# Twelve expert tiles normalised by twos instead of fours, each step one slot behind the last

## The chip, the cores and the metric

The kernel runs on one core of a Trainium2 chip. The time is the device time of one execution in microseconds (us), and the number for a kernel is the median of its runs. The engines are TensorE (PE), VectorE (DVE), ScalarE (ACT), GpSimd (POOL) and SyncE (SP); each works through its own list of instructions in order and waits on semaphores for the others.

## The reference, cut to what matters

There are 4096 tokens of 256 numbers. Attention comes first, then a layer norm, then a feed-forward layer in which each token uses one of eight experts (a 256 x 256 matrix and a bias), then a second layer norm.

```
x = _layernorm(x + _L0_attn_ref(x, ...), axis=-1)
x = _layernorm(x + _L0_ffn_ref(x, tile_sigs, W, b), axis=-1)

# inside _L0_ffn_ref
scores = jnp.einsum('bsd,td->bst', x, jnp.sign(tile_sigs))
idx = jnp.argmax(scores, axis=-1)
all_out = jnp.einsum('bsd,tde->bste', x, W) + b[None, None]
out = jnp.take_along_axis(all_out, idx[:, :, None, None], axis=2)

# _layernorm(x): (x - mean) / sqrt(var + 1e-5), over the 256 numbers of a token
```

## The kernel before, in words

Tokens are worked on in 32 tiles of 128, in 16 pairs. After attention and the first norm a tile's tokens get a row number by expert, and POOL scatters the tile to a buffer in device memory with an indirect DMA (`scatter_x1`, L495); I call these scatters t0 to t31. The buffer is then read back as up to 39 expert tiles, each of which holds tokens of one expert (`xs`, loaded by SP at L429). For each expert tile n, in this order: PE transposes it (`expert_transposes`, L1104), ACT saves the transpose (`save_xsT`, L581, and at the end of a group the token numbers `xs_id`, L584), PE multiplies by the expert's matrix (`expert_products`, L1117), DVE adds the bias (`add_bias`, L868) and takes the statistics (L879) and, for a whole group at once, the moments (L884), ACT makes the reciprocal deviations for the group with Ln and Exp (L590, L592), DVE the shifts (`expert_shifts`, L874), ACT normalises each tile (`normalise_expert`, L599, which writes `o_sb`), and POOL scatters it to the output (`scatter_out`, L504); I call these scatters o0 to o38. The identity is added to the experts' matrices beforehand, so the product already holds x + expert(x).

Order is written out by hand. Every engine runs the same loop over slots `S`, and in each slot does what the slot functions put there. Engines aren't kept in step by the slots; the slots only fix the order within an engine. A pair p of attention tiles starts at slot 4p + 20 and its steps follow at fixed distances: `contexts` (PE) at +1 and +3, `divide` (DVE) at +4, `add_tokens` at +5, statistics and moments at +6, shifts at +7, the norm's two tiles (ACT) at +8, `token_transposes` (PE) at +9, `save_x1T` (ACT) at +10, `scores` (PE) at +11, and at the end of a group of tiles `route` (DVE) at +12, `ranks` (PE) at +13, `place` (DVE, which gives the row numbers) at +14, and from +15 on the group's scatters, one a slot. The last pair, 15, starts at slot 80.

The first 12 expert tiles are "paced": tile n is transposed at slot 72 + 2n, between the last attention pairs. The others follow one a slot from slot 96. A tile's product, bias and statistics come 2, 3 and 4 slots after its transposes; a group's deviations and shifts 5 slots after the transposes of its last tile, and its normalisations and output scatters from 6 slots after them on. Groups are of four tiles.

Expert tiles can only be loaded once the scatters that fill them have landed: tiles 0 to 7 need t0 to t15, 8 to 15 need t23, 16 to 19 need t27, and 20 to 38 need t31. Which rows a tile takes comes from a table that DVE works out (`tables`, L793 and following). For the last part SP also stores filler rows behind each expert's last row, eight DMAs (L416), for which it waits on the counts (`pads_ready`, L799). SP's loop does this in order: the loads of 16 to 19, the eight filler stores, four reads of the row table (L407), then the load of tile 20. A load of a group of four waits until `xs_id` of the tiles that had the same eight places before is saved, so tile 16 waits for that of tile 11:

```
                    if n >= XS_RING and n % GROUP == 0:

                        sp.wait_ge(xs_id_saved, n // GROUP - XS_RING // GROUP + 1)
```

POOL's loop takes in each slot first the scatters of `x1` and then those of the output:

```
                for t in scatters.get(S, ()):
                    scatter_x1(t)
                for n in norms_c.get(S, ()):
                    scatter_out(n)
```

Of the kernel before, what the change touches and what calls it, by code (L numbers as in the profile page):

```python
# [64 lines left out]
EXPERT_TILES = 39  # L65
GROUP = 4
CUT_GROUP = [max(g for g in range(len(GROUP_SIZES)) if GROUP_FIRST[g] < c) for c in CUTS]
EARLY_SLOT = 72
PACED = 12
# [3 lines left out]
def c_slot(n):  # L73
    return EARLY_SLOT + 2 * n if n < PACED else EARLY_SLOT + 2 * PACED + n - PACED


def group_of(n):
    return range(n - n % GROUP, min(n - n % GROUP + GROUP, EXPERT_TILES))


def ends_group(n):
    return n == group_of(n)[-1]
# [3 lines left out]
    return slice(group_of(n)[0], group_of(n)[-1] + 1)  # L86


NORM_SLOTS = []
for _n in range(EXPERT_TILES):  # L90
    _slot = c_slot(group_of(_n)[-1]) + 6 + (_n % GROUP) * (2 if _n < PACED - GROUP else 1)
    NORM_SLOTS.append(max([_slot] + [other + 1 for other in NORM_SLOTS[-1:]]))


def norm_slot(n):
    return NORM_SLOTS[n]


def at(slot_of, count, lag=0):
    out = {}  # L100
    for i in range(count):
        out.setdefault(slot_of(i) + lag, []).append(i)
    return out


def build(nc, x, xT, Wq, Wk, WfqT, WfkT, WvT, bq, bk, bv, bfq, bfk, sigsT, W, b, out):
# [17 lines left out]
    XT_RING, X_RING, E_RING, ET_RING, Y_RING, XS_RING = 4, 16, 4, 11, 8, 8  # L124
# [3 lines left out]
    with ExitStack() as ctx:  # L128
# [171 lines left out]
        xs_loaded, xs_id_saved = sems("xs_loaded", XS_RING), sem("xs_id_saved")  # L300
# [52 lines left out]
        pairs = at(pair_slot, PAIRS)  # L353
        groups = at(group_slot, len(GROUP_SIZES))
        gs, kvs = at(g_slot, NT), at(kv_slot, BATCHES)
        tiles_c, norms_c = at(c_slot, EXPERT_TILES), at(norm_slot, EXPERT_TILES)
        cut_at = {group_slot(g): k for k, g in enumerate(CUT_GROUP)}

        def scatter_slot(t):
# [9 lines left out]
        def _(sp):  # L369
# [40 lines left out]
            for k, (first_n, count) in enumerate(zip(PHASE_FIRST, ROW_TILES)):  # L410
                last = k == len(CUTS) - 1
                if last:
                    sp.wait_ge(pads_ready, 1)
                    for e in range(X):
                        end = sp.value_load(pad_tab[0:1, e:e + 1], min_val=0, max_val=FILL)  # L415
                        sp.dma_start(rows[bass.ds(end, P), :], filler[:, :]).then_inc(pads_stored, 16)  # L416
                sp.wait_ge(row_tab_ready, k + 1)
                for n in range(first_n, first_n + count):
                    if n % GROUP == 0:
                        start = first_rows(n, GROUP)  # L420
                    if n == first_n:
                        sp.wait_ge(rows_stored[k], 16 * (CUTS[k] - (CUTS[k - 1] if k else 0)))
                        if last:
                            sp.wait_ge(pads_stored, 16 * X)
                            sp.wait_ge(fill_stored, 16)
                    if n >= XS_RING and n % GROUP == 0:

                        sp.wait_ge(xs_id_saved, n // GROUP - XS_RING // GROUP + 1)
                    sp.dma_start(xs[:, n % XS_RING, :], rows[bass.ds(start[n % GROUP], P), :]  # L429
                                 ).then_inc(xs_loaded[n % XS_RING], 16)  # L430
            for slot in range(Y_RING):
# [4 lines left out]
        def _(pool):  # L436
# [62 lines left out]

            def scatter_out(n):  # L500

                pool.wait_ge(xs_id_saved, n // GROUP + 1)
                pool.wait_ge(f_normed, n + 1)
                pool.indirect_dma_start(  # L504
                    out=out, out_offset=bass.IndirectOffsetOnAxis(ap=xs_id[:, n:n + 1], axis=0),
                    in_=o_sb[:, n % Y_RING, :], in_offset=None, bounds_check=last_token,
                    oob_is_err=False).then_inc(out_stored[n % Y_RING], 16)
# [13 lines left out]
        def _(act):  # L521
# [64 lines left out]

            def expert_deviations(n):
                cols = group_cols(n)
                act.wait_ge(f_mv, n // GROUP + 1)
                act.activation(c_lnv[:, cols], c_mv[:, cols, 1], ACT.Ln, bias=eps[:, 0:1]).then_inc(f_lnv, 1)  # L590
                act.wait_ge(f_lnv, n // GROUP + 1)
                act.activation(c_rstd[:, cols], c_lnv[:, cols], ACT.Exp, scale=-0.5).then_inc(f_rstd, 1)  # L592

            def normalise_expert(n):
                slot = n % Y_RING
                act.wait_ge(f_nmr, n // GROUP + 1)
                if n >= Y_RING:
                    act.wait_ge(out_stored[slot], 16 * (n // Y_RING))
                act.activation(o_sb[:, slot, :], yc[:, slot, :], ACT.Identity, scale=c_rstd[:, n:n + 1],  # L599
                               bias=c_nmr[:, n:n + 1]).then_inc(f_normed, 1)  # L600

            act.wait_ge(consts_v, 7)
            for S in range(SLOTS):
                for p in pairs.get(S - 7, ()):
                    deviations(p)
                for t in fronts.get(S - 1, ()):
                    scale_keys(t)
                for t in fronts.get(S - 3, ()):
                    save_eT(t)
                for p in pairs.get(S - 10, ()):  # L610
                    save_x1T(p)
                for b in kvs.get(S + 1, ()):
                    save_gT(b)
                for p in pairs.get(S - 8, ()):
                    normalise(2 * p)
                    normalise(2 * p + 1)
                for t in fronts.get(S, ()):
                    key_exponents(t)
                    query_exponents(t)
                for n in tiles_c.get(S - 1, ()):  # L620
                    save_xsT(n)
                for n in tiles_c.get(S - 5, ()):
                    if ends_group(n):
                        expert_deviations(n)
                for n in norms_c.get(S, ()):
                    normalise_expert(n)
# [4 lines left out]
        def _(dve):  # L631
# [238 lines left out]

            def expert_shifts(n):
                cols = group_cols(n)
                dve.wait_ge(f_rstd, n // GROUP + 1)
                dve.scalar_tensor_tensor(out=c_nmr[:, cols], in0=c_mv[:, cols, 0], scalar=-1.0,  # L874
                                         in1=c_rstd[:, cols], op0=ALU.mult, op1=ALU.mult).then_inc(f_nmr, 1)

# [22 lines left out]
            for S in range(SLOTS):  # L899
# [44 lines left out]
                    for _ in table:  # L944
                        pass

                for n in tiles_c.get(S - 3, ()):
                    if starts_word(n):
                        word = load_experts(dve, n)
                    add_bias(n, word)  # L950
                for n in tiles_c.get(S - 4, ()):
                    expert_statistics(n)
                    if ends_group(n):
                        expert_moments(n)
                for n in tiles_c.get(S - 5, ()):
                    if ends_group(n):
                        expert_shifts(n)

# [2 lines left out]
        def _(pe):  # L961
# [171 lines left out]
            for S in range(SLOTS):  # L1133
# [20 lines left out]
                for n in tiles_c.get(S, ()):  # L1154
                    if n == 0:
                        pe.wait_ge(w_ready, 2)
                    expert_transposes(n)
                for n in tiles_c.get(S - 2, ()):
                    if starts_word(n):
                        word = load_experts(pe, n)  # L1160
                    expert_products(n, word)
# [28 lines left out]
```

## Time and profile before

| what | value |
|---|---|
| median of 3 runs | 227.49 us (225.86 to 230.69) |
| the profiled execution | 227.29 us, of which the span is 225.6 us |
| mean granted TensorE clock | 0.926 of full speed |
| PE busy | 187.6 us (83%) |
| DVE busy | 154.2 us (68%) |
| ACT busy | 125.2 us (56%) |
| POOL busy | 102.2 us (45%) |

The span goes from the first to the last instruction of the profiled execution; the time has 1.7 us more that lie around it. Times in rows are counted from the span's start. Busy shares are means over stages with different limits.

### The profile page before, as it was taken

Reading aid. Unit: us, or ns where it says so; the run is one execution under the profiler, and the core shown is the slowest. Engines: PE = TensorE matmul, PEld = TensorE weight load, DVE = VectorE, ACT = ScalarE, POOL = GpSimd, SP = SyncE. Lnnn points to the kernel's source line nnn. Section 1 sums busy time; section 2 is a strip of 40 time slices with the busy share of each in tenths; the row PEclk is TensorE's granted clock in tenths of the full one; section 3 lists DMA queues with packets and bytes.
Section 4 is the critical chain, followed back from the end, with each engine's and each line's share of the span. In section 5 each row is a group of like instructions: output and inputs, shape, how many; then the busy total and the mean of one; then the engine's idle time right before and its main releaser. Section 6 shows DMA issues by size and latency. Waiting matters only on the chain.

```text
span 225.6 us, 4528 instructions
## 1 busy us (share of the span) xinstructions
PE 187.6 (83%) x1068; PEld 157.1 (70%) x1068; DVE 154.2 (68%) x647; ACT 125.2 (56%) x353; POOL 102.2 (45%) x133
## 2 busy tenths in 40 slices
PE   6589999999998999999999589986986699993000
PEld 2467888888896888899898589775865478882000
DVE  0457666688889889789887885999885527776000
ACT  2016657457673775865786444455643447887200
POOL 6001331222354324765717143436677635777760
PEclk9999999999999999999999957999697969999555
DMA  4961449500630501613301172115666675732210
GB/s 123 353 224 48 142 129 349 174 0 3 247 128 3 186 0 46 242 55 97 135 1 51 54 199 84 51 49 168 180 195 249 190 214 147 220 122 74 87 42 0
DMA packets 21225, 28.56 MB, mean 127 GB/s; under 512 B 3117, under 2 KB 16942, under 8 KB 21072
## 3 DMA queue, kind: packets, MB, share of 16 engines
q1 hardware_dynamic: 17168, 19.34, 27.3%
q0 software_dynamic: 3456, 8.66, 10.5%
q10 hardware_dynamic: 576, 0.26, 0.6%
q8 instruction: 10, 0.16, 0.3%
q14 instruction: 15, 0.12, 0.2%
HBM read 18.52 MB, written 10.65 MB: 129 GB/s over the span
## 4 chain that ended last, share of the span: by engine, by line
PE 59%; DVE 11%; issue 8%; DMA 6%; SPq 5%; POOL 4%; ACT 3%; DVEq 1%; POOLq 1%; ACTq 0%
PE bank L990 20%; PE bank L1006 13%; PE pair_banks L1040 6%; POOL out L504 4%; PE bank L1117 4%; PE bank L1065 4%; DMA xT_sb<-in_xT 3%; PE bank L1030 3%; PE bank L1050 3%; PE pair_banks L1117 2%; PE bank L1017 2%; SPq L415 2%; DVE ctxn L717 2%; DMA xs<-routed_rows 1%; SPq L416 1%
## 5 line engine op out<-in xcount | busy, mean ns | idle before, releaser
L990 PE MATMUL bank<-wkq,xTs 128*128 128x512 f32 (+1 forms) x198 | 52.3, 400 | 2.5 <-DVE wkq L643 1.5
L504 POOL DMA_INDIRECT out<-o_sb,xs_id x39 | 37.9, 972 | 22.6 <-ACT o_sb L599 15.2
L495 POOL DMA_INDIRECT routed_rows<-x,row_of x32 | 32.6, 1020 | 20.7 <-DVE row_of L779 12.6
L488 POOL TENSOR_TENSOR esum<-esum,ekn 128x256 f32<-128x256 f32 x24 | 20.1, 837 | 48.2 <-ACT ekn L539 48.2
L1117 PE MATMUL bank<-w_sb,xsT 128*128 x128 | 37.2, 418 | 4.7 <-DVE yc L868 2.7
L990 PEld LDWEIGHTS bank<-wkq,xTs 128*128 128x128 f32 x198 | 34.1, 189 | 8.8 <-DVE wkq L643 1.9
L567 ACT ACTIVATE ek<-neg_s,neg_max 128x256 f32<-128x256 f32 x32 | 16.3, 509 | 41.5 <-DVE neg_max L679 41.5
L1006 PE MATMUL bank<-ekn,x_sb 128*128 128x256 f32 x128 | 32.6, 380 | 0.5 <-ACT ekn L539 0.3
L1117 PEld LDWEIGHTS bank<-w_sb,xsT 128*128 128x128 f32 x128 | 23.9, 208 | 8.9 <-issue 6.7
L1006 PEld LDWEIGHTS bank<-ekn,x_sb 128*128 128x128 f32 x128 | 23.8, 189 | 5.4 <-issue 1.2
L1040 PE MATMUL pair_banks<-kvd,eT_sb 128*128 128x136 f32 x128 | 21.6, 294 | 3.7 <-DVE ctxn L717 2.8
L599 ACT ACTIVATE o_sb<-yc,c_nmr,c_rstd 128x256 f32<-128x256 f32 x39 | 22.9, 597 | 2.4 <-DMA out<-o_sb,xs_id 1.3
L868 DVE TENSOR_TENSOR yc<-bank,bias_sb 128x256 f32<-128x256 f32 x32 | 13.5, 423 | 12.6 <-PE bank L1117 10.3
L1040 PEld LDWEIGHTS pair_banks<-kvd,eT_sb 128*128 128x128 f32 x128 | 18.1, 199 | 5.3 <-issue 5.1
L679 DVE CUSTOM_DVE_ANT_0 neg_s<-bank,bk_row 128x256 f32<-128x256 f32 x32 | 13.5, 421 | 10.1 <-PE bank L990 9.8
L562 ACT ACTIVATE x<-y,nmr,rstd 128x256 f32<-128x256 f32 x32 | 17.5, 594 | 1.4 <-DVE nmr L740 1.4
L574 ACT ACTIVATE eq<-neg_s,neg_max 128x256 f32<-128x256 f32 x32 | 15.8, 494 | 3.9 <-DVE neg_max L679 3.9
L1065 PEld LDWEIGHTS bank<-sign,x1T 128*128 128x128 f32 x128 | 16.7, 202 | 0.9 <-ACT x1T L552 0.4
L1065 PE MATMUL bank<-sign,x1T 128*128 128x8 f32 x128 | 16.3, 254 | 0.2 <-ACT x1T L552 0.2
L879 DVE BATCH_NORM_STATS2 c_stats<-yc 128x6 f32<-128x256 f32 x39 | 16.1, 416 | 0.0
L539 ACT ACTIVATE ekn<-ek,rz 128x256 f32<-128x256 f32 x32 | 15.8, 494 | 0.0
L581 ACT COPY xsT<-bank 128x256 f32<-128x256 f32 x32 | 11.5, 360 | 6.8 <-PE bank L1104 6.7
(124 smaller groups left out, 318.9 us busy)
## 6 DMA issues: line engine op xcount, KB each, us to landing
xs<-routed_rows SPq DMA_DIRECT2D x39, 132.0 KB, 2.3
xT_sb<-in_xT SPq DMA_DIRECT2D x8, 512.0 KB, 4.5
x_sb<-in_x SPq DMA_DIRECT2D x8, 512.0 KB, 5.0
w_sb<-in_W SPq DMA_DIRECT2D x2, 1024.0 KB, 9.1
routed_rows<-filler SPq DMA_DIRECT2D x8, 132.0 KB
bias_sb<-in_b SPq DMA_DIRECT2D x1, 1024.0 KB, 7.1
out<-o_sb,xs_id POOLq DMA_INDIRECT x39, 2.5
routed_rows<-x,row_of POOLq DMA_INDIRECT x32, 2.6
```

Source lines behind the costliest of these rows:

```text
L488: pool.tensor_tensor(esum[:, b % 2, :], first_in, ekn[:, t % E_RING, :], ALU.add).then_inc(esum_ready, 1)
L495: pool.indirect_dma_start(out=rows, out_offset=bass.IndirectOffsetOnAxis(ap=row_of[:, t:t + 1], axis=0), in_=x1[:, t, :], in_offset=None, ...
L504: pool.indirect_dma_start(out=out, out_offset=bass.IndirectOffsetOnAxis(ap=xs_id[:, n:n + 1], axis=0), in_=o_sb[:, n % Y_RING, :], in_offs ...
L562: act.activation(x1[:, t, 0:E], y[:, t % Y_RING, :], ACT.Identity, scale=rstd[:, t:t + 1], bias=nmr[:, t:t + 1]).then_inc(x1_ready, 1)
L567: act.activation(ek[:, t % 2, :], neg_s[:, t % 3, 0, :], ACT.Exp, scale=-1.0, bias=neg_max[:, t % 3, 0:1], accum_out=zsum[:, t % 2:t % 2 + ...
L599: act.activation(o_sb[:, slot, :], yc[:, slot, :], ACT.Identity, scale=c_rstd[:, n:n + 1], bias=c_nmr[:, n:n + 1]).then_inc(f_normed, 1)
L879: dve.bn_stats(c_stats[:, n, :], yc[:, n % Y_RING, :]).then_inc(f_stats, 1)
L990: last = pe.matmul(proj_ps[t % 2][:, part, :], xTs[:, t % XT_RING, xi, c, :], wkq[:, wi, c, part, :], start=(xi + wi + c == 0), stop=((xi, ...
L1006: last = pe.matmul(gT_ps[:, c, :], x_sb[:, t % X_RING, c * P:(c + 1) * P], ekn[:, t % E_RING, :], start=(k == 0 and c == 0), stop=(k == BA ...
L1040: last = pe.matmul(ctx_pair[:, t % 2, h, :], eT_sb[:, t % ET_RING, h, :], kvd[:, t // BATCH % 2, h, :], start=True, stop=True)
L1065: last = pe.matmul(score_ps[:, 2 * p + t - GROUP_FIRST[g], :], x1T[:, p % 2, t, c, :], sign[:, c, :], start=(c == 0), stop=(c == 1))
L1117: last = pe.matmul(f_ps(n), xsT[:, n % 4, c, :], w_sb[:, c, expert_columns(word, n)], start=(c == 0), stop=(c == 1))
```

## The change

For the 12 paced tiles, groups are of two and not of four (the other 27 tiles keep six groups of four and one of three). A paced tile's transpose is saved in the slot in which it is made (before: one later), its product comes 1 slot after the transposes (before: 2), its bias and its statistics both 2 slots after (before: 3 and 4), its group's deviations and shifts 3 slots after the transposes of the group's last tile (before: 5), and its normalisations and output scatters 4 and 5 slots after those transposes (before: from 6 on, every second slot in the first two groups). For the other tiles every distance stays as it was. So o0 and o1 stand in slots 78 and 79 (before: 84 and 86), o2 and o3 in 82 and 83 (88 and 90), o4 and o5 in 86 and 87 (92 and 94), o6 and o7 in 90 and 91 (96 and 98), o8 and o9 in 94 and 95 (100 and 101), o10 and o11 in 98 and 99 (102 and 103). The scatters t20 to t23 stand in slots 79 to 82, t24 to t27 in 87 to 90, t28 to t31 in 95 to 98, as before. The counts of semaphores go by the new groups.

```
+EXPERT_GROUPS = [2] * (PACED // 2) + [4] * 6 + [3]
+EXPERT_GROUP_FIRST = [sum(EXPERT_GROUPS[:g]) for g in range(len(EXPERT_GROUPS))]
+
+def group_index(n):
+    return max(g for g in range(len(EXPERT_GROUPS)) if EXPERT_GROUP_FIRST[g] <= n)
+
 def group_of(n):
-    return range(n - n % GROUP, min(n - n % GROUP + GROUP, EXPERT_TILES))
+    g = group_index(n)
+    return range(EXPERT_GROUP_FIRST[g], EXPERT_GROUP_FIRST[g] + EXPERT_GROUPS[g])
...
-NORM_SLOTS = []
-for _n in range(EXPERT_TILES):
-    _slot = c_slot(group_of(_n)[-1]) + 6 + (_n % GROUP) * (2 if _n < PACED - GROUP else 1)
-    NORM_SLOTS.append(max([_slot] + [other + 1 for other in NORM_SLOTS[-1:]]))
+def save_slot(n):
+    return c_slot(n) + (0 if n < PACED else 1)
+
+def product_slot(n):
+    return c_slot(n) + (1 if n < PACED else 2)
+
+def bias_slot(n):
+    return product_slot(n) + 1
+
+def stats_slot(n):
+    return product_slot(n) + (1 if n < PACED else 2)
+
+def deviation_slot(n):
+    return stats_slot(group_of(n)[-1]) + 1
 
 def norm_slot(n):
-    return NORM_SLOTS[n]
+    return deviation_slot(n) + 1 + n - group_of(n)[0]
...
-                        sp.wait_ge(xs_id_saved, n // GROUP - XS_RING // GROUP + 1)
+                        sp.wait_ge(xs_id_saved, group_index(n - XS_RING + GROUP - 1) + 1)
...
             def scatter_out(n):
-                pool.wait_ge(xs_id_saved, n // GROUP + 1)
+                pool.wait_ge(xs_id_saved, group_index(n) + 1)
...
-                for n in tiles_c.get(S - 1, ()):
+                for n in saves_c.get(S, ()):
                     save_xsT(n)
-                for n in tiles_c.get(S - 5, ()):
+                for n in deviations_c.get(S, ()):
                     if ends_group(n):
                         expert_deviations(n)
...
-                for n in tiles_c.get(S - 3, ()):
+                for n in biases_c.get(S, ()):
                     if starts_word(n):
                         word = load_experts(dve, n)
                     add_bias(n, word)
-                for n in tiles_c.get(S - 4, ()):
+                for n in stats_c.get(S, ()):
                     expert_statistics(n)
                     if ends_group(n):
                         expert_moments(n)
-                for n in tiles_c.get(S - 5, ()):
+                for n in deviations_c.get(S, ()):
                     if ends_group(n):
                         expert_shifts(n)
...
-                for n in tiles_c.get(S - 2, ()):
+                for n in products_c.get(S, ()):
                     if starts_word(n):
                         word = load_experts(pe, n)
                     expert_products(n, word)
```

## Rows read from the trace of the kernel before

**Rows 1.** Chain that ended last, from 150 us on: start us, us, what

```profile
161.84 2.88 DMA routed_rows<-x,row_of
164.88 0.33 SPq L429
...
167.55 0.36 SPq L416
...
177.91 0.35 SPq L429
...
182.31 1.92 PE bank L1117 x4
...
187.24 0.87 PE bank L1117 x4
...
218.40 0.97 POOL out L504
```

**Rows 2.** POOL in order of time: t23, t24, o2, t27, t31, o12, o15

```profile
147.21 1.45 POOL L495 DMA_INDIRECT routed_rows<-x,row_of  x1 [0.30 <-issue]
...
155.80 0.97 POOL L495 DMA_INDIRECT routed_rows<-x,row_of  x1 [0.30 <-issue]
...
159.29 0.97 POOL L504 DMA_INDIRECT out<-o_sb,xs_id  x1 [1.24 <-ACT o_sb L599]
...
161.84 0.97 POOL L495 DMA_INDIRECT routed_rows<-x,row_of  x1 [0.31 <-issue]
...
172.06 0.97 POOL L495 DMA_INDIRECT routed_rows<-x,row_of  x1 [0.30 <-issue]
...
182.25 0.97 POOL L504 DMA_INDIRECT out<-o_sb,xs_id  x1 [2.84 <-ACT o_sb L599]
...
189.03 0.97 POOL L504 DMA_INDIRECT out<-o_sb,xs_id  x1 [1.72 <-ACT o_sb L599]
```

**Rows 3.** ACT in order of time: o2 normalised, xs_id of tiles 8 to 11

```profile
157.92 0.59 ACT L599 ACTIVATE o_sb<-yc,c_nmr,c_rstd 128x256 f32<-128x256 f32 x1
...
164.43 0.20 ACT L584 COPY xs_id<-xs 128x4 int32<-128x4 int32 x1
```

**Rows 4.** DVE in order of time, 138 to 177 us

```profile
138.19 0.16 DVE L740 SCALAR_TENSOR_TENSOR nmr<-mv,rstd 128x2 f32<-128x2 f32 x1 [1.54 <-ACT rstd L546]
...
151.91 0.69 DVE L717 TENSOR_TENSOR ctxn<-pair_banks,rden 128x512 f32<-128x512 f32 x1
...
153.41 0.41 DVE L879 BATCH_NORM_STATS2 c_stats<-yc 128x6 f32<-128x256 f32 x1
...
163.32 0.19 DVE L764 TENSOR_TENSOR onehot<-falling,first 128x32 f16<-128x32 f32 x1
...
164.62 0.18 DVE L771 TENSOR_TENSOR at_row<-bank,onehot 128x32 f32<-128x32 f32 x1
...
165.87 0.15 DVE L799 CAST pad_tab<-bank 128x8 int32<-128x8 f32 x1
...
170.12 0.41 DVE L868 TENSOR_TENSOR yc<-bank,bias_sb 128x256 f32<-128x256 f32 x1
170.56 0.43 DVE L879 BATCH_NORM_STATS2 c_stats<-yc 128x6 f32<-128x256 f32 x1
170.91 0.36 DVE L884 BATCH_NORM_AGGREGATE c_mv<-c_stats 128x2 f32<-128x6 f32 x4
...
171.87 0.16 DVE L874 SCALAR_TENSOR_TENSOR c_nmr<-c_mv,c_rstd 128x4 f32<-128x4 f32 x1
...
176.24 0.42 DVE L868 TENSOR_TENSOR yc<-bank,bias_sb 128x256 f32<-128x256 f32 x1 [0.72 <-PE bank L1117]
176.58 0.42 DVE L879 BATCH_NORM_STATS2 c_stats<-yc 128x6 f32<-128x256 f32 x1
```

**Rows 5.** SP in order of time: loads of tiles 8 to 11

```profile
152.68 1.90 SPq L429 DMA_DIRECT2D xs<-routed_rows  x4
```

**Rows 6.** Stretches: busy us and instructions by engine, granted clock, DMA share, GB/s

```profile
182.00:183.00 1.00, 1.00 (x4) 0.75 (x3) 0.71 (x2) 0.65 (x2) 0.75 (x1) 0.50 0.33 54
```

More of the change, by code:

```diff
@@ L355, in build @@
         gs, kvs = at(g_slot, NT), at(kv_slot, BATCHES)
-        tiles_c, norms_c = at(c_slot, EXPERT_TILES), at(norm_slot, EXPERT_TILES)
+        tiles_c, saves_c = at(c_slot, EXPERT_TILES), at(save_slot, EXPERT_TILES)
+        products_c, biases_c = at(product_slot, EXPERT_TILES), at(bias_slot, EXPERT_TILES)
+        stats_c, norms_c = at(stats_slot, EXPERT_TILES), at(norm_slot, EXPERT_TILES)
+        deviations_c = at(deviation_slot, EXPERT_TILES)
         cut_at = {group_slot(g): k for k, g in enumerate(CUT_GROUP)}
@@ L588, in expert_deviations @@
                 cols = group_cols(n)
-                act.wait_ge(f_mv, n // GROUP + 1)
+                act.wait_ge(f_mv, group_index(n) + 1)
                 act.activation(c_lnv[:, cols], c_mv[:, cols, 1], ACT.Ln, bias=eps[:, 0:1]).then_inc(f_lnv, 1)
-                act.wait_ge(f_lnv, n // GROUP + 1)
+                act.wait_ge(f_lnv, group_index(n) + 1)
                 act.activation(c_rstd[:, cols], c_lnv[:, cols], ACT.Exp, scale=-0.5).then_inc(f_rstd, 1)
@@ L595, in normalise_expert @@
                 slot = n % Y_RING
-                act.wait_ge(f_nmr, n // GROUP + 1)
+                act.wait_ge(f_nmr, group_index(n) + 1)
                 if n >= Y_RING:
@@ L872, in expert_shifts @@
                 cols = group_cols(n)
-                dve.wait_ge(f_rstd, n // GROUP + 1)
+                dve.wait_ge(f_rstd, group_index(n) + 1)
                 dve.scalar_tensor_tensor(out=c_nmr[:, cols], in0=c_mv[:, cols, 0], scalar=-1.0,
```

## Prediction

> **What bounds the kernel now.** I read the chain that ended last first, backwards from its end, because the change touches a stretch (slots 74 to 103, some 134 to 180 us) that lies 45 us before the end; the question is what carries a delay or a gain there to the end. The last link is POOL's o38, which starts at 218.40 us [rows 1]. From o15, at 189.03, POOL does nothing but output scatters, each right behind the other [rows 2]: 24 of them, so (218.40 - 189.03) / 23 = 1.277 us apiece, 0.97 busy and 0.30 of issue. This tail is of fixed length, and none of the 12 paced tiles is in it. So the end moves as o15 moves.
>
> What sets o15? POOL sits idle for 2.84 us ahead of o12 and again ahead of o15, waiting for ACT's normalisation [rows 2]. In ACT's order o12 (slot 105) stands behind the save of tile 20's transpose, so behind the load of tile 20. The chain gives what holds that load [rows 1]: t27 is scattered at 161.84 and lands after 2.88 us, at 164.72; SP then issues the loads of 16 to 19 from 164.88, the first filler store at 167.55, eight of these and four table reads, and at 177.91 the load of tile 20. From 164.88 to 177.91, 13.03 us, SP works without a stop that another engine could end sooner. So the time of the change is the shift of one event: **SP's load of tile 16**. It has two gates, nearly level: t27's landing (164.72) and `xs_id` of tile 11, whose copy runs from 164.43 to 164.63 [rows 3].
>
> Two other events must only not become late. The counts for the filler are written at 165.87 [rows 4], while SP's first filler store comes 1.68 us later. And t31, scattered at 172.06 [rows 2], would land by 174.94 if it takes as long as t27, while its load is issued at 177.91: about 3 us to spare.
>
> **The change part by part.** *Where o0 to o11 go.* They are issued sooner, but all of them are already done before o12, in POOL time that ends in the 2.84 us idle ahead of o12 [rows 2]. By itself this is worth nothing at the end. It matters only through what it is put ahead of on POOL. Before, o2 stands in front of t26 and t27, and POOL waits 1.24 us for it [rows 2]. After, the order is o4, t24, o5, t25, t26, t27: o2 has gone, o4 and o5 have come.
>
> *Gate one, t27.* Before, pair 15 is divided at 151.91 and the statistics of tile 4 start at 153.41 [rows 4]. I take pair 15's divide as unmoved (see DVE, below). After, slot 84 holds at that place bias and statistics of tile 5 and the moments of 4 and 5. Statistics that need the bias just made start 0.44 us after it (170.12 to 170.56), moments 0.35 after that (170.91), two moments take about 0.25 (estimate: four take 0.36) [rows 4]: 153.41 + 0.44 + 0.35 + 0.25 = 154.45. From the end of the moments to the shifts, with Ln and Exp on ACT between, it was 171.87 - 171.27 = 0.60 [rows 4]; the shift takes 0.16; so o4 is normalised from about 155.25. POOL started o2 1.37 us after ACT began to normalise it (157.92 to 159.29) [rows 2, 3]; so o4 goes out at 156.6, where t24 stood at 155.80. t27 is five places behind: 156.6 + 5 x 1.277 = **163.0, against 161.84: 1.2 us late**. o5 isn't waited for: it is normalised behind pair 15's deviations, in time for 157.9.
>
> *Gate two, `xs_id` of tile 11.* Its save moves from slot 95 to 94, one slot earlier, but in ACT's list it now stands behind the deviations of tiles 8 and 9 (slot 93), which wait for DVE. DVE's onehot of the last routing starts at 163.32 [rows 4]; behind it come now bias and statistics of 9 and the moments of 8 and 9: 163.5 + 0.44 + 0.35 + 0.25 = 164.55, Ln and Exp until 165.05, the save and the copy another 0.5: **165.55 against 164.63, 0.9 late**. Both gates say about the same, and neither hides the other; the later one counts, 1.2 us.
>
> *The counts.* The last `place` on DVE (slot 94) stands behind the shifts of 8 and 9, which need 0.60 after the moments: 165.15 + 0.15 = 165.3 for what was at 164.62; the counts go to about 166.5. SP comes to them near 167.9 + 0.2, so this is covered; if SP were 1.2 us earlier it would set the filler.
>
> *t31.* o6, o7 and o8 stand ahead of t28, and o9 behind it. o8 needs the shifts of 8 and 9 and goes out near 167.1; t31 is five places behind: 173.5, landed at 176.4. The new load of tile 20 is due at 179.1. Covered by 2.7 us.
>
> *t23.* o0 and o1 now mix with t20 to t23. o0 follows pair 13's divide (which stands just behind the shifts at 138.19 [rows 4], so near 140) by the same 156.6 - 151.9 = 4.7 us: 145 at the latest; t23 is five places behind it, 151.3 (before 147.21 [rows 2], so 4.1 us late); with 2.88 us it lands at 154.2, and the load of tile 8, before at 152.68 [rows 5], slips by some 1.7 us. PE transposes tile 8 in slot 88, ahead of pair 15's token transposes, at some 156 us; the loads had 2 to 3 us to spare there. Covered, barely; uncovered it would cost up to 1 us.
>
> *DVE.* Added up to slot 96: one tile's statistics more (0.34), two moments (0.2), three shifts (3 x 0.16), and ten or eleven statistics that follow directly on their own bias: 0.44 instead of the 0.34 between a bias and statistics of another tile (176.24 to 176.58) [rows 4], so 11 x 0.10 = 1.1. Together 2.1 us if DVE never waited. Against it stand gaps that the new work fills: 1.54 us ahead of pair 12's shifts (138.19) [rows 4], and smaller ones like it in each later pair. Up to pair 15's divide five tiles are through, so 0.5 of added stall and one or two shifts, against 1.5 or more of gap of which perhaps half is filled: zero within 1 us either way, and I take zero. That is the softest number here, and it shifts all of the above. ACT's added Ln, Exp and copies (three of each) lie in its idle time.
>
> On the 0.10 us: the Trainium skill ("VectorE: DVE Perf Modes", section "The DRAIN you can't avoid") says that a next operation waits for the pipe to empty anyway and that a semaphore between two chained operations costs nothing extra. The two pairs of rows differ by 0.10 and so speak against it here [rows 4]; by the page the stall would be nil and the sum some 0.6 us less, +0.6 in place of +1.2.
>
> **Sum.** 0 (DVE up to slot 84) + 1.2 (load of tile 16) + 0 (tail) on the profiled 227.29 gives 228.5 us. The median of the runs shown is 0.2 above that execution, so I say **228.6**, half a per cent slower.
>
> **The rivals.** *POOL is set free* (t27 no longer waits for o2, DVE's gaps are filled). If DVE gets to pair 15's divide 2 us sooner, t27 is 0.8 early, but then the counts, at 165.87 and little moved, let the filler start at most some 1.5 us sooner: 226 us. For it speaks the 1.24 us that POOL waits for o2; against it, that o4 and o5 are put in the same way.
>
> *PE's clock.* The chain has a product of tile 19 that takes 1.92 us where one at full clock takes 0.87 [rows 1]; the granted clock there is 0.50, the lower level of 1.2 GHz [rows 6], after PE stood idle for tile 20's load. If PE is kept busier and stays at 2.4 GHz, some 1.5 us go: 227; with the rival above 224.5, and with every gap of DVE filled too 222.5. That last is the only way I see to 2% faster.
>
> *A closed ring* (slower). The product is now one slot behind the transposes and DVE's bias one behind that, ahead of the pair's own shifts. If the product isn't done when DVE has finished the pair's moments, DVE stands, shifts and normalisation of the pair come later, and with them the ACT save that PE's next product waits for. I find 1 to 1.5 us of room at this place in each pair; below zero room each of some ten tiles would cost what a product at low clock takes longer, 1.92 - 0.87 = 1.05 less what is hidden, say 0.5 to 1: 5 to 10 us, 233 to 238. It decides where PE's product ends after the pair's moments.
>
> *Nothing changes*: t27 and `xs_id` come out within 0.5 us, 227.4.
>
> **How the numbers follow.** Forecast (+0.6 to +3): 0.50, about 228.6, its own range 227.9 to 230.5. Nothing changes: 0.14. POOL set free or PE's clock, up to 2% faster: 0.20, 224.5 to 227. All of these together, beyond 2% faster: 0.05. Closed ring: 0.11. The range 224.5 to 231.8 leaves out the closed ring and the best case; its upper end takes in the DVE terms uncovered (2.1) and 1 us for tile 8. A measurement of this kernel, whose three runs spread over 2%, can tell about 2% (4.5 us) from no change: faster 0.05, same 0.84, slower 0.11.
>
> **What would show it.** POOL's order o4, t24, o5, t25, t26, t27 with t27 near 163.0; `xs_id` of tile 11 near 165.6; load of tile 16 near 166.1 and of tile 20 near 179.1; o15 near 190.2 and 24 scatters at 1.277 behind it. Wrong would be: t27 before 161, pair 15's divide off 151.9 by more than 1 us, DVE waiting for PE ahead of each paced bias, or a POOL tail that isn't closed.

## The result and the profile after

The change made the kernel slower: 231.93 us median (230.90 to 234.04, 4 runs) against 227.45 (225.86 to 230.69, 4 runs), a ratio of 1.0207 with a 95% interval of 1.0147 to 1.0267. The forecast was 228.6 with a range up to 231.8, so the sign was right and the size too small: 1.1 forecast, 4.5 measured. Medians here are over all runs; ratios leave out, for each kernel, the runs more than 1.5% above its fastest (the profiled runs of e3 and e7 below are among these), so the two needn't agree.

The profiled execution took 230.90 us with a span of 229.1. From SP's load of tile 16 on, the chain that ended last has the same links as before [rows 1], later. Ahead of that load it comes through the last onehot and `xs_id` of tile 11, where it came through t27's landing before (start us, us, what):

```profile
167.53 0.20 DVE onehot L792
...
168.18 1.12 PE bank L1145 x4
...
169.83 0.20 ACT xs_id L612
170.25 0.33 SPq L457
...
172.92 0.36 SPq L444
...
187.47 0.87 PE bank L1145 x4
...
221.91 0.97 POOL out L532
```

Tile 16's load starts at 170.25, where it was 164.88, and what released it is `xs_id` of tile 11, ending at 170.03 (before 164.63 [rows 3]). The filler follows at 172.92 (167.55), and the last output scatter at 221.91 (218.40).

POOL in order of time, for [rows 2]: t23, o4, t24, t27, t31, o12, o15:

```profile
153.12 0.97 POOL L523 DMA_INDIRECT routed_rows<-x,row_of  x1 [0.30 <-ACT o_sb L627]
...
159.95 0.97 POOL L532 DMA_INDIRECT out<-o_sb,xs_id  x1 [3.29 <-ACT o_sb L627]
161.22 0.97 POOL L523 DMA_INDIRECT routed_rows<-x,row_of  x1 [0.31 <-ACT x L590]
...
166.34 0.97 POOL L523 DMA_INDIRECT routed_rows<-x,row_of  x1 [0.30 <-issue]
...
177.70 0.97 POOL L523 DMA_INDIRECT routed_rows<-x,row_of  x1 [0.30 <-ACT o_sb L627]
...
187.85 0.97 POOL L532 DMA_INDIRECT out<-o_sb,xs_id  x1 [6.62 <-ACT o_sb L627]
...
192.51 0.97 POOL L532 DMA_INDIRECT out<-o_sb,xs_id  x1 [1.11 <-ACT o_sb L627]
```

The order is the forecast one, o4, t24, o5, t25, t26, t27, and t27 is 4.5 us later. The tail from o15 on is as long as before: 221.91 - 192.51 = 29.40 against 29.37.

Now DVE, where the lateness starts. First the bias of tile 0 and the divides of pairs 13 and 14 in the kernel before:

```profile
139.34 0.42 DVE L868 TENSOR_TENSOR yc<-bank,bias_sb 128x256 f32<-128x256 f32 x1 [0.99 <-PE bank L1117]
...
140.06 0.69 DVE L717 TENSOR_TENSOR ctxn<-pair_banks,rden 128x512 f32<-128x512 f32 x1
...
145.64 0.69 DVE L717 TENSOR_TENSOR ctxn<-pair_banks,rden 128x512 f32<-128x512 f32 x1
```

And DVE in the changed kernel, the divides of pairs 12 to 15, the biases of tiles 0 and 7, the last routing, the counts:

```profile
135.27 0.69 DVE L745 TENSOR_TENSOR ctxn<-pair_banks,rden 128x512 f32<-128x512 f32 x1
...
140.00 0.42 DVE L896 TENSOR_TENSOR yc<-bank,bias_sb 128x256 f32<-128x256 f32 x1 [2.25 <-PE bank L1145]
...
141.40 0.69 DVE L745 TENSOR_TENSOR ctxn<-pair_banks,rden 128x512 f32<-128x512 f32 x1
...
147.36 0.69 DVE L745 TENSOR_TENSOR ctxn<-pair_banks,rden 128x512 f32<-128x512 f32 x1
...
153.97 0.69 DVE L745 TENSOR_TENSOR ctxn<-pair_banks,rden 128x512 f32<-128x512 f32 x1
...
162.02 0.42 DVE L896 TENSOR_TENSOR yc<-bank,bias_sb 128x256 f32<-128x256 f32 x1 [1.59 <-PE bank L1145]
...
167.53 0.19 DVE L792 TENSOR_TENSOR onehot<-falling,first 128x32 f16<-128x32 f32 x1
...
171.08 0.15 DVE L827 CAST pad_tab<-bank 128x8 int32<-128x8 f32 x1
```

Pair 12's divide comes at 135.27, against 134.17 before. Up to there the two kernels do the same work in the same order but for the first saved transpose, and in the twelve other profiles this divide stands anywhere from 133.6 to 138.2. So no step of the change accounts for 1.1 us of the 3.5 us between the two spans, and all times below are counted from this divide. Of the 1.1 us, 0.41 stand at pair 11's divide already (129.67 against 129.26). The other 0.69 are in the one period behind it: PE's granted clock falls to its lower level at about 129.2 us in the change and at 130.8 before, and four of PE's matmuls take 1.25 us and not 0.70. That period is 5.58 to 5.60 us in ten of the eleven profiles with any part of the change, and 4.73 to 5.21 in e3, before, e8 and e12. Why is open, so it isn't shown that these 0.7 us have nothing to do with the change. In the table, "period" is from one divide to the next, and "low clock" says whether the granted clock was at about 0.50, the lower level of 1.2 GHz, for 3 us or more between 150 and 168 us. All are worked out from one profile each.

| us from pair 12's divide | before | change | e9 change again | e1 twos, old distances | e2 fours, new distances | e7 PE kept busy | e10 statistics later | e12 before, gates opened |
|---|---|---|---|---|---|---|---|---|
| period 13 to 14 | 5.58 | 5.96 | 5.96 | 5.83 | 5.56 | 5.96 | 5.75 | 5.57 |
| period 14 to 15 | 6.27 | 6.61 | 6.60 | 6.22 | 7.02 | 6.61 | 6.29 | 6.27 |
| pair 15's divide to last onehot | 11.41 | 13.56 | 13.56 | 11.64 | 13.73 | 11.99 | 13.17 | 11.31 |
| last onehot | 29.15 | 32.26 | 32.39 | 29.96 | 32.70 | 30.74 | 31.64 | 30.25 |
| t27 scattered | 27.67 | 31.07 | 31.05 | 29.95 | 27.25 | 30.65 | 30.30 | 26.67 |
| `xs_id` of tile 11, end | 30.46 | 34.76 | 34.90 | 31.29 | 35.20 | 34.23 | 34.14 | 31.56 |
| first filler store | 33.38 | 37.65 | 38.86 | 35.58 | 38.11 | 37.23 | 37.29 | 33.71 |
| o15 | 54.86 | 57.24 | 60.05 | 56.59 | 57.85 | 56.70 | 56.14 | 51.47 |
| o38 | 84.23 | 86.64 | 89.39 | 85.95 | 87.20 | 86.06 | 85.54 | 80.87 |
| low clock, 150 to 168 | yes, 3.4 us | yes | yes | no | yes | no | yes | no |

### The profile page after: what moved, and what is told of

The parts are those of the page before. It is cut to its first block, busy times and chain, and to the rows that moved or that the text cites. A ratio compares the mean times of both kernels' runs of the same rounds, so it can differ in the third digit from the quotient of the medians.

```text
span 229.1 us, 4541 instructions
## 1 busy us (share of the span) xinstructions
PE 191.5 (84%) x1068; PEld 160.7 (70%) x1068; DVE 156.4 (68%) x650; ACT 127.3 (56%) x362; POOL 101.6 (44%) x133
## 4 chain that ended last, share of the span: by engine, by line
PE 65%; DVE 12%; issue 5%; SPq 5%; DMA 3%; POOL 3%; ACT 2%; POOLq 1%; DVEq 0%; ACTq 0%
PE bank L1018 20%; PE bank L1034 12%; PE bank L1145 8%; PE pair_banks L1068 6%; PE bank L1093 4%; POOL out L532 3%; PE bank L1058 3%; PE bank L1078 3%; DMA w_raw<-in_WfkT 2%; PE pair_banks L1145 2%; PE bank L995 2%; SPq L443 2%; PE bank L1045 2%; PE bank L1132 2%; DVE ctxn L745 1%
## 5 line engine op out<-in xcount | busy, mean ns | idle before, releaser
L1145 PE MATMUL bank<-w_sb,xsT 128*128 x128 | 38.6, 431 | 0.5 <-issue 0.3
L1145 PEld LDWEIGHTS bank<-w_sb,xsT 128*128 128x128 f32 x128 | 24.5, 213 | 4.1 <-issue 1.6
L1068 PE MATMUL pair_banks<-kvd,eT_sb 128*128 128x136 f32 x128 | 22.2, 299 | 4.3 <-DVE ctxn L745 3.6
L1093 PEld LDWEIGHTS bank<-sign,x1T 128*128 128x128 f32 x128 | 17.3, 209 | 0.9 <-ACT x1T L580 0.6
L1093 PE MATMUL bank<-sign,x1T 128*128 128x8 f32 x128 | 17.3, 262 | 0.2 <-ACT x1T L580 0.2
```

What stands on the lines that cost most here:

```text
L1068: last = pe.matmul(ctx_pair[:, t % 2, h, :], eT_sb[:, t % ET_RING, h, :], kvd[:, t // BATCH % 2, h, :], start=True, stop=True)
L1093: last = pe.matmul(score_ps[:, 2 * p + t - GROUP_FIRST[g], :], x1T[:, p % 2, t, c, :], sign[:, c, :], start=(c == 0), stop=(c == 1))
L1145: last = pe.matmul(f_ps(n), xsT[:, n % 4, c, :], w_sb[:, c, expert_columns(word, n)], start=(c == 0), stop=(c == 1))
```

## The experiments

The theories were: D, the shorter distances between a tile's steps cost; G, the smaller groups cost; Q, POOL's order costs; R, DVE stands at a bias until PE has its product (the closed ring); C, PE's low clock; W, DVE's own added work. Each of the first seven, e10 and e11 is an edit of the changed kernel.

**e1, groups of two at the old distances.**

```
 def save_slot(n):
-    return c_slot(n) + (0 if n < PACED else 1)
+    return c_slot(n) + 1
 def product_slot(n):
-    return c_slot(n) + (1 if n < PACED else 2)
+    return c_slot(n) + 2
 def stats_slot(n):
-    return product_slot(n) + (1 if n < PACED else 2)
+    return product_slot(n) + 2
```

> Groups of two, but every distance of before (save 1, product 2, bias 3, statistics 4, deviations 5, normalisations 6 and 7 slots behind the transposes). Theory D (the shorter distances cost: DVE's bias comes so soon behind PE's product that DVE and PE wait for each other, and the last routing comes late): like before, 227.5 to 228.5, with the copy of tile 11's xs_id within 1 us of 164.6. Theory G (the smaller groups cost: three more Ln, Exp, copies and shifts, and their waits): about 231, like the change. Theory Q (POOL's order costs: output scatters in front of t24 to t31): 229, since o4 and o5 stand among t24 to t27 here as well.

Measured: 231.69 us median beside 229.20, ratio 1.016 (1.006 to 1.026). The last onehot is only 0.8 us later than before, and yet the end is late. In this profile the filler follows t27 by 5.63 us, as before (5.71): gate one holds, with o4 and o5 among t24 to t27, and t27 is 2.3 us late. By its time alone this run fits G's forecast (231), but what G adds on DVE shows as 0.8 us at the onehot, and of t27's 2.3 us one more scatter ahead of it (o5) makes 1.28. So the profile speaks for Q in this kernel, where D is absent; G isn't ruled out for the rest.

**e2, groups of four at the new distances.**

```
-EXPERT_GROUPS = [2] * (PACED // 2) + [4] * 6 + [3]
+EXPERT_GROUPS = [4] * (PACED // 4) + [4] * 6 + [3]
```

> Groups of four, with the change's distances (save 0, product 1, bias and statistics 2, deviations 3, normalisations from 4 slots on, one a slot). Theory D: about 231 to 232, like the change, with DVE's waits for PE ahead of the biases still there. Theory G: 227.5 to 228, like before. Theory Q: 228 to 230; o4 to o7 are in slots 90 to 93 here, so only o4 is ahead of t27's slot end and none before t24.

Measured: 232.92 us beside 229.20, ratio 1.023 (1.011 to 1.036). t27 isn't late at all (27.25), the onehot is 3.6 us late, and `xs_id` of tile 11 (35.20) holds the load: D. By the ratios either half of the change costs about as much as the whole (1.016 and 1.023 beside 1.021), each by another of the two gates in its one profile, so the two don't add up.

**e3, the change with the old output slots.**

```
 def norm_slot(n):
+    if n < PACED:
+        return 84 + 2 * n if n < 8 else 92 + n
     return deviation_slot(n) + 1 + n - group_of(n)[0]
```

> The change, but with the normalisations and output scatters of the twelve tiles in the slots of before (84 to 90, 92 to 98 by twos, 100 to 103). Theory D: 231 to 232, as the change. Theory Q: 227.5 to 228.5, as before. Theory G: 231, as the change.

Measured: 231.93 us beside 229.20, ratio 1.012 (1.000 to 1.024). Onehot at 31.82, `xs_id` at 34.33, periods 5.96 and 6.59: in the profile the change's lateness stays when POOL gets the old order back, as `xs_id` holds the load by itself. The time, from few runs, is too uncertain to say how much of the loss stays.

**e4, twelve places for loaded tiles.**

```
-    XT_RING, X_RING, E_RING, ET_RING, Y_RING, XS_RING = 4, 16, 4, 11, 8, 8
+    XT_RING, X_RING, E_RING, ET_RING, Y_RING, XS_RING = 4, 16, 4, 11, 8, 12
```

> The change, with twelve places for loaded expert tiles instead of eight, so that SP's load of tile 16 waits for xs_id of tile 7 and not of tile 11. If that one wait carries the loss (its copy ended 5.4 us later than before): about 228. If the landing of t27 and the counts for the filler are as late, as theory D has it (the trace of the changed kernel has t27 at 166.34, which would land near 169.2, and the counts at 171.1): 230 to 231, under 1 us gained.

Measured: 229.64 us beside 229.20, ratio 1.008 (1.003 to 1.013). In the profile the first filler store is only 0.8 us sooner (36.85): with `xs_id` out of the way t27 holds it, 5.79 us ahead, and the counts, 0.91 us ahead, all but hold it too. So all three gates are late together, behind one late routing, as D says; the time gained more than this profile accounts for.

**e5, bias and statistics one slot later.**

```
 def bias_slot(n):
-    return product_slot(n) + 1
+    return product_slot(n) + (2 if n < PACED else 1)
 def stats_slot(n):
-    return product_slot(n) + (1 if n < PACED else 2)
+    return product_slot(n) + 2
```

> The change, with bias and statistics of the twelve tiles 3 and not 2 slots behind the transposes (product still 1 behind), deviations 4 behind. Counted from pair 12's divide, the last routing's onehot came at 29.2 us before the change, 32.3 with it, 30.0 with twos at the old distances, 32.7 with fours at the new. Theory R (a closed ring: DVE stands at a paced bias until PE has its product, 1.59 us ahead of tile 7's, and carries that into the last routing): onehot at 30 to 31, 229.5 to 230.5 for the whole beside about 232 for the change. Theory C (PE's low clock between 156 and 163 us sets it, whatever DVE does): onehot stays at 32 or more, 231 to 232.

Measured: 236.07 us beside 229.77 (no interval; the best run took 231.91). The onehot came at 34.17 and not at 30 to 31: R's remedy made it worse. With the biases behind the pair's shifts again, nothing covers the wait for ACT's deviations, and these now stand behind the save of a transpose that moved to the earlier slot: DVE waits 2.75 us ahead of pair 12's shifts (1.54 before) and 0.53, 0.23 and 0.55 ahead of the next three.

**e6, the product back at its old slot.**

```
 def product_slot(n):
-    return c_slot(n) + (1 if n < PACED else 2)
+    return c_slot(n) + 2
```

> The change, with the product back at 2 slots behind the transposes, and bias and statistics both 3 behind, deviations 4. DVE is as close behind PE's product as in the change (one slot), but PE's order is that of before. Theory R in its narrow form (closeness of bias to product): as the change, onehot at 32, 231 to 232. If PE's order is what makes the product late (it now stands behind the token transposes and the scores): onehot at 30 to 31, about 230. Theory C: onehot at 32.

Measured: 230.36 us beside 229.77, ratio 1.006 (1.000 to 1.012). Onehot at 33.42, with the same waits for the deviations as in e5 (1.90, 0.55, 0.23, 0.55). No theory had that pair of numbers: the routing is later than in the change and the time is better. The later routing doesn't reach the load: `xs_id` of tile 11 ends at 34.73 and o38 starts at 86.41, level with the change (34.76 and 86.64). Why the runs are faster than the change's the one profile doesn't show, and this stays open.

**e7, PE kept busy in slot 85.**

```
                 for t in ctxs.get(S, ()):
                     contexts(t)
+                if S == 85:
+                    stay_warm(10)
...
+                if S == 85:
+                    stay_warm(4)
                 for g in groups.get(S - 13, ()):
                     ranks(g)
...
+            def stay_warm(count):
+                pe.wait_ge(f_biased, 5)
+                for _ in range(count):
+                    pe.matmul(bank[0][:, 0:E], ones[:, :], ones[:, None, :].to_broadcast([P, 2, P]),
+                              start=True, stop=True)
```

> The change, with 14 matmuls of 256 columns of no use in PE's slot 85, ten ahead of the token transposes of pair 14 and four behind them, about 1.5 us at full clock, where PE waited 1.32 and 0.63 us. Theory C: the granted clock stays up from 154 to 163 us, the products there take 1.0 to 1.1 and not 1.7 to 2.0, onehot at 30 to 31 and 230 in all. Theory R: the clock may stay up, DVE's wait ahead of tile 7's bias goes with it since the product is sooner; if the clock stays up and onehot still comes at 32, the clock isn't the cause.

Measured: 231.04 us median beside 229.77; the ratio, from 3 of its 10 runs, is 0.998 (0.991 to 1.006). The profile answers the question of the clock, though not what it is worth at the end: this execution took 230.98 us, and the change's first 230.90. Stretches of 2 us in the kernel before, the change and e7 (PE, PEld, DVE, ACT, POOL busy, then granted clock, DMA share, GB/s):

```profile
152.00:154.00 2.00, 1.15 (x11) 0.70 (x11) 1.97 (x12) 1.74 (x4) 0.81 (x1) 1.00 0.15 30
154.00:156.00 2.00, 2.00 (x15) 1.68 (x15) 1.97 (x9) 0.00 (x0) 1.33 (x3) 1.00 0.93 275
...
160.00:162.00 2.00, 2.00 (x10) 1.63 (x9) 1.20 (x10) 1.22 (x5) 1.39 (x3) 0.63 0.54 168
```

```profile
152.00:154.00 2.00, 1.07 (x6) 0.68 (x5) 1.88 (x11) 1.75 (x5) 1.70 (x2) 1.00 0.37 135
154.00:156.00 2.00, 0.94 (x9) 0.61 (x9) 1.94 (x10) 0.59 (x2) 1.39 (x3) 1.00 0.23 84
...
160.00:162.00 2.00, 2.00 (x7) 1.53 (x7) 0.36 (x3) 1.06 (x3) 1.69 (x2) 0.50 0.82 224
```

```profile
152.00:154.00 2.00, 2.00 (x16) 1.81 (x16) 1.92 (x11) 1.45 (x4) 1.39 (x3) 1.00 0.19 68
154.00:156.00 2.00, 1.78 (x16) 1.40 (x15) 1.97 (x13) 1.35 (x3) 1.70 (x2) 1.00 0.37 135
...
160.00:162.00 2.00, 1.11 (x7) 0.74 (x6) 1.85 (x8) 1.97 (x6) 1.40 (x2) 1.00 0.65 171
```

In the change PE is half idle from 152 to 156 and then runs at the lower level until about 163; in e7 it is busy there and stays at the full one. PE in the change and then in e7, the waits ahead of pair 14's transposes and of tile 7's product:

```profile
154.39 0.65 PE L1078 MATMUL bank<-ident,x 128*128 128x128 f32 x4 [1.32 <-ACT x L590]
155.68 0.19 PE L1106 MATMUL bank<-onehot,before 128*128 128x32 f16 x1 [0.63 <-DVE onehot L792]
...
159.66 2.05 PE L1145 MATMUL bank<-w_sb,xsT 128*128 x4
```

```profile
159.65 1.11 PE L1151 MATMUL bank<-w_sb,xsT 128*128 x4
```

Tile 7's product takes 1.11 and not 2.05, DVE's wait of 1.59 us ahead of that tile's bias is gone, and the stretch from pair 15's divide to the onehot is 11.99 and not 13.56. So C holds for 1.6 us, and R's wait was a result of it. But `xs_id` of tile 11 gains only 0.5 (34.23), since the clock now falls from 168 on, where tile 10's product stands ahead of tile 11's transposes.

**e8, the kernel before with the gates opened.** An edit of the kernel before: twelve places as in e4, and

```
+def out_slot(n):
+    return norm_slot(n) if n < 2 or n > 7 else 90 if n < 4 else 98
...
-                for n in norms_c.get(S, ()):
+                for n in outs_c.get(S, ()):
                     scatter_out(n)
...
-                    for e in range(X):
+                    for e in range(X - ACT_PADS):
...
+            def store_pads():
+                act.wait_ge(pads_ready, 1)
+                for e in range(X - ACT_PADS, X):
+                    end = act.value_load(pad_tab[0:1, e:e + 1], min_val=0, max_val=FILL)
+                    act.dma_start(rows[bass.ds(end, P), :], filler[:, :]).then_inc(pads_stored, 16)
...
+                if S == 100:
+                    store_pads()
```

with `ACT_PADS = 3` and `outs_c = at(out_slot, EXPERT_TILES)`.

> The kernel before, not the change, with the gates of tile 16's and tile 20's loads opened: twelve places for loaded tiles, o2 and o3 scattered behind t27 and o4 to o7 behind t31, and three of the eight filler stores issued by ACT in its slot 100 instead of by SP. If the chain through SP's list is what sets the end, as the prediction has it: the first filler store 0.7 us sooner, the load of tile 20 about 3.5 us sooner, 223.5 to 224.5 where before is 227.5. If the end is set elsewhere (PE, or POOL's tail from the start): 227.

Measured: 226.09 us beside 229.77, ratio 0.988 (0.983 to 0.993). Counted from pair 12's divide t27 is 2.2 us sooner and the first filler 0.9, but tile 20's load (176.61) only 0.7, since it now waited for ACT's stores, issued from 172.10 to 174.96. The chain through SP's list is real, but the gain is smaller than forecast; part of it was held up by where ACT's stores stood, which e12 tries.

**e9, the change again.** No edit.

> The change itself once more, for a second profile of it and more runs. Theory W (DVE's own added work delays the pairs, the same in every execution: the two middle pair periods, from divide to divide, 0.3 to 0.4 us longer each, gaps on DVE there under 0.5): periods of 5.96 and 6.61 us again, against 5.58 and 6.27 before. Theory C (PE's low clock between 156 and 163 us makes the rest, and isn't the same in every execution): the stretch from pair 15's divide to the last onehot is 13.4 to 13.7 if the clock falls there and about 12 if it doesn't. Time 230.5 to 232.5.

Measured: 233.68 us beside 229.56, ratio 1.023 (1.015 to 1.031). The two middle periods repeat to 0.01 us, and so does 13.56 with the low clock. What differs is the tail. POOL in e9, o12 and o15:

```profile
188.99 0.97 POOL L532 DMA_INDIRECT out<-o_sb,xs_id  x1 [7.62 <-ACT o_sb L627]
...
195.34 0.97 POOL L532 DMA_INDIRECT out<-o_sb,xs_id  x1 [1.31 <-ACT o_sb L627]
```

From o12 to o15 it took 6.35 us here, 6.78 before and 4.66 in the change's first profile, where tile 19's product took 0.87 us at full clock and not 1.92 [rows 1]. The first profile got 2.1 us back there. For this kernel it looks like luck: the mean granted clock of its ten runs is 0.896 to 0.909, and the first profile has the highest and, with 230.90 us, the shortest time; e9 is nearer to the medians. In the other edits with new distances the short form is the common one: seven of eight took 4.1 to 4.7 us.

**e10, statistics one slot later.**

```
 def stats_slot(n):
-    return product_slot(n) + (1 if n < PACED else 2)
+    return product_slot(n) + 2
```

> The change, with only the statistics one slot later (3 slots behind the transposes, bias still 2, deviations 4), so that they no longer follow on their own bias. The stall of 0.10 us for each goes. Theory W: the middle periods 0.2 us shorter than in the change, 5.75 and 6.4; pair 15's divide to onehot 0.4 shorter at the same clock; in all 0.5 to 1 us sooner, 230 to 231.5. If the stall is no part of it: periods as in the change, 231 to 232.

Measured: 230.90 us beside 229.56, ratio 1.014 (1.007 to 1.021). The middle periods are 0.21 and 0.32 us shorter than in the change, two stalls of 0.10 and a little more, and 13.17 against 13.56 in the last stretch at the same low clock. The period from pair 12's divide to pair 13's is 0.30 longer (6.43 against 6.13; 6.27 in e9), so pair 15's divide comes only 0.2 to 0.4 sooner. W holds for the stalls.

**e11, the change with the gates opened.** As e8, on the changed kernel, with ACT's stores in slot 97 and

```
+def out_slot(n):
+    return max(norm_slot(n), 82 if n < 3 else 90 if 4 <= n < 7 else 98 if 8 <= n < 10 else 0)
```

> The change with the gates opened: twelve places, the output scatters of the twelve tiles on POOL behind the group of x1 scatters in whose slots they stood (o0 to o2 behind t23, o4 to o6 behind t27, o8 and o9 behind t31), three of eight filler stores from ACT in slot 97, where it waits for DVE. The filler then starts with the counts (0.9 behind them), tile 20's load comes 4 us sooner than in the change: 227 to 228.5. It stays behind the kernel before with the same gates opened by the lateness of the counts, about 4 us in the two profiles (1.5 to 4 us in time).

Measured: 232.11 us beside 229.56, ratio 1.012 (1.004 to 1.020). The gates opened as expected (filler 0.90 behind the counts; tile 20's load at 44.45 from pair 12's divide, 3.8 sooner than in the change), but o12 didn't come sooner (52.44 against 52.58): with the load out of the way PE's own work on tiles 12 to 19 is next. Tile 13's product is at the lower clock (2.04 us), and ahead of it PE waits 2.56 us for one of ACT's saves, which here stands behind ACT's three stores (2.03 in the change). The expected gain was off the path.

**e12, the kernel before with the gates opened, ACT's stores one slot sooner.** As e8, with

```
-                if S == 100:
+                if S == 99:
                     store_pads()
```

> The kernel before with gates opened as in the run before this one of that kind, but ACT stores its three fillers in slot 99, where it waited 3.15 us for DVE, and not in slot 100, where the stores held up the saves of tile 16 and the load of tile 20 waited for them until 176.6. Load of tile 20 at about 173.5, the saves 2.5 us sooner: 223 to 225, against 226 there and 229 for the kernel before.

Measured: 224.23 us beside 229.56, ratio 0.978 (0.970 to 0.986): faster than both kernels. Tile 20's load comes 41.03 us behind pair 12's divide, 2.0 sooner than in e8. POOL in e12, from t31 on:

```profile
170.63 0.97 POOL L501 DMA_INDIRECT routed_rows<-x,row_of  x1 [0.30 <-issue]
171.91 0.97 POOL L510 DMA_INDIRECT out<-o_sb,xs_id  x1 [0.31 <-issue]
...
185.97 0.97 POOL L510 DMA_INDIRECT out<-o_sb,xs_id  x1 [0.30 <-issue]
```

Behind t31 POOL no longer waits for anything: o15 follows 12 places later (15.34 us, 1.278 apiece), without the idle ahead of o12 and o15 [rows 2].

## Why the prediction was too small

**What held.** The end moves as o15 moves, and the tail is fixed (29.37 and 29.40). SP's load of tile 16 carries the delay, by the two gates t27 and `xs_id` of tile 11: in before and the change the first filler store comes 2.92 and 2.89 behind `xs_id`; in e1 and e4 5.63 and 5.79 behind t27. POOL's order came out as forecast. Gate two's own added steps, from the onehot to the end of the `xs_id` copy, were forecast at +0.9; the profile has 2.50 against 1.31, so +1.2. Tile 8 and t31 were covered: t23 came 5.9 us later than before (4.1 forecast), and PE still didn't wait for tile 8.

**The step that failed** is the term for DVE: "Up to pair 15's divide five tiles are through, so 0.5 of added stall and one or two shifts, against 1.5 or more of gap of which perhaps half is filled: zero within 1 us either way, and I take zero." With it the last onehot was left where it stood, at 163.32 [rows 4]. The sign of being wrong that the prediction named for this term came true: pair 15's divide is at 153.97, 2.06 us off. Measured from pair 12's divide, pair 15's divide is 0.96 us later and the onehot 3.11. Three things make it up:

- *Gaps that weren't there.* From pair 12's divide to the onehot DVE is busy for 26.20 us, against 24.08 before: the prediction's sum of added work (2.1 us "if DVE never waited") was right. But DVE also stands for 6.06 us and not 5.07, so the gaps took in none of it, where the prediction had them half filled; in e7, with the clock kept up, DVE is as busy and stands for 4.54, so they take in a quarter. The 1.54 us ahead of pair 12's shifts [rows 4] and the 0.99 behind them are gaps of one period, and the change has 2.25 us ahead of tile 0's bias in their place. In the two periods behind, DVE stood for 0.5 and 0.2 us before the change and 0.4 in each with it, so added work lengthens them: +0.38 and +0.34. e10 takes 0.5 us off these two by removing the stalls alone.
- *From pair 15's divide to the onehot the prediction had no term at all.* With PE at full clock it is 0.6 to 0.7 us of added DVE work (11.99 in e7 against 11.31 in e12).
- *PE's clock*, 1.57 us (13.56 against 11.99 in e7). The prediction had the clock as a rival, but only as a gain at tile 20. Here it was a loss: the later pairs leave PE half idle from 152 on, and in eight of the ten profiles with the new distances or some of them (all but e7, and e5, where it falls from 168 on) the clock is low for 5 us or more between 154 and 168. Of the four profiles at the old distances (before, e1, e8, e12) one has it, for 3.4 us. The mean granted clock of whole runs goes the same way: 0.896 to 0.909 in the change's ten runs, 0.915 to 0.940 in e7's ten, 0.926 on average in the kernel before's 17 runs beside e9.

So 0.96 + 0.58 + 1.57 + 1.19 = 4.30 us at tile 11's `xs_id`, where the forecast had 0.9 and, by t27, 1.2 in all; the first filler store is 4.27 late, and the medians 4.5. That these two are so near each other is in part luck: at o15 the change's two profiles are 2.4 and 5.2 late.

As to t27: it was 3.4 late and not 1.2, and would have held the load 0.8 us sooner than `xs_id` did. Beyond the 1.2 of the forecast 0.96 come with pair 15's divide and 0.3 on DVE behind it (the moments of tiles 4 and 5 end 2.84 us after the divide, where the prediction has 2.54). Another 0.95 is a step that the prediction left out: ACT normalises o4 1.76 us after these moments and not 0.8, as two saves, one of which waits for PE, stand ahead of it in ACT's list. DVE, then ACT:

```profile
156.51 0.30 DVE L912 BATCH_NORM_AGGREGATE c_mv<-c_stats 128x2 f32<-128x6 f32 x2
```

```profile
157.28 0.57 ACT L580 COPY x1T<-bank 128x512 f32<-128x512 f32 x1
158.20 0.37 ACT L609 COPY xsT<-bank 128x256 f32<-128x256 f32 x1 [0.35 <-PE bank L1132]
...
158.57 0.60 ACT L627 ACTIVATE o_sb<-yc,c_nmr,c_rstd 128x256 f32<-128x256 f32 x1
```

On the 0.10 us of stall behind a bias, where the Trainium skill ("VectorE: DVE Perf Modes", section "The DRAIN you can't avoid") has it that a semaphore between chained operations costs nothing extra (measured there on eight tensor_copy), e10 sides with the rows: separated from their biases, the statistics make the periods 0.21 and 0.32 us shorter, with the work the same.

**The rivals.** *A closed ring* came nearest in sign, and the sign it looked for was there: DVE waiting 1.59 us for PE at tile 7's bias. But keeping PE busy removed it without moving any step, and giving DVE a slot more (e5) made things worse. *POOL set free* didn't happen in the change. In e8 and e12 the scatters of `x1` do go first and t27 is 2.2 and 1.0 us sooner, but these edits open two more gates at once, so how much of their gain is POOL's isn't shown. *PE's clock* came with the other sign, as said above.

Open: why e6 is faster in time than its profile suggests, how much of e7's gain reaches the end, and whether the 0.7 us ahead of pair 12's divide belong to the change.

## What to carry to other kernels

Before work is counted as filling an engine's gaps, read the gaps of each period by itself: one gap of 1.5 us at the start of a stretch says nothing for the three periods behind it. When a transfer waits on several events that all hang on one late step, opening one gate gains only the distance to the next; open all, and then ask what work stands behind. In an in-order queue, put the scatter that others wait for ahead of the one that nobody waits for: that, with more places for loaded tiles and a serial list of DMA issues shared out, was worth 2% here (e12; the three weren't taken apart) where regrouping the work cost 2%.

## What the runs showed of the hardware

- TensorE's granted clock fell to 0.50, the lower level, after a stretch in which PE had been half idle (1.07 and 0.94 of 2 us busy), though PE had work at once afterwards, and stayed there for about 6.8 us; 14 matmuls of no use in that place kept it at 1.00.
- A prefix of 134 us that both kernels share ended anywhere from 133.6 to 138.2 us in fourteen profiles. Two spans can't be compared without a common event inside.
- In e9 one issue of a load by SP took 1.42 us where it takes 0.33.
